# Four masked graph layers on eight cores: transposes by pairs, a new order at the layer boundaries, two more mask products on TensorE

## The chip, the cores and the metric

One Trainium2 chip, all 8 of its cores. Each core computes one of the 8 batch items, and no core talks to another. The metric is the time of the device, in microseconds (us), of the slowest core.

## The reference, cut to what matters

```python
# x: (8, 1024, 128) float32, adj: (1024, 1024), about 0.8% ones, symmetric, with the diagonal
h = relu(layernorm(x)); x = x + L0(h)   # e = (h Ws)(h Wt)^T; softmax(where(adj > 0, e, -9e15)) @ (h Wc)
h = relu(layernorm(x)); x = x + L1(h)   # 4 heads of 32: softmax(mask(Q K^T / sqrt(32))) @ V, @ Wo.T + bo
h = relu(layernorm(x)); x = x + L2(h)   # GAT: v = layernorm((h*gate + shift) W)*gamma + beta
                                        #   e = leaky_relu(s1[i] + s2[j]); elu(softmax(mask(e)) @ v + v)
h = relu(layernorm(x)); x = x + L3(h)   # GAT without norm, residual or elu: softmax(mask(e)) @ (h W)
```

Every layer needs a layer norm of all 1024 rows, keys of all rows, and for each row the sum over all 1024 keys.

## The kernel before, in words

**Tiles and steps.** x lies in SBUF as 8 tiles of 128 rows, in two halves of 4 tiles. Layers 0, 2 and 3 go through 16 steps: half of the queries (512) by one tile of 128 keys. Layer 1 goes through 32 steps: 8 units (half by head), each 4 steps of two key tiles. A step is a score product on TensorE (S2), an exponential on ScalarE (EXP), and three steps later the product with the values (AV).

**The schedule.** make_schedule writes out one list of items by hand. Each engine walks through the whole list and executes its own part of each item, in that order and no other; engines meet at semaphores. So what stands before an item in the list stands before it in the queue of each engine that has a part in both.

**Items that matter here.** LN: statistics of a half, on VectorE (bn_stats and bn_aggr). NR: the normalised rows hn, on VectorE, or on ScalarE for the halves in ACT_ROWS. T: four transposes on TensorE, then the relu into h_t on ScalarE. QK and QL: projection, high part (ScalarE) and low part (VectorE) of queries or keys. S1: a product of 128 queries by 512 keys, whose masked row maximum VectorE then takes; 8 of them make up a unit, and M turns their result into a row. V: values; in layer 2 gate_values on VectorE. G: the same row maximum for the GAT layers. C, CB, CM: the shift of each row, spread to all partitions (CB), or spread with the mask added by an extra product (CM). Z is the exponent on VectorE, ZM adds the mask to it on GpSimd; ZF, for the steps in FUSED, is the exponent with the mask in it, out of the bank that CM filled. WARM and FILL are products whose result nobody reads. DIV, POS, ELU finish a half.

**Banks.** Three PSUM banks (slots 0, 1, 2) rotate over the items in ROTATED, in the order of the list: an item waits until the reader of the item three places before it is done. Items in HELD_BANK stand outside the rotation. In layer 1, slot 2 is shared with the sums of the units: units of even number sum in bank 2, those of odd number in bank 7, and items in slot 2 use whichever of the two is not open. So the first AV of a unit waits for the reader of the last slot 2 item in its bank, and an item in slot 2 waits until the head before has been read out (OUT, four small operations of VectorE).

**Stacked operands.** For layer 1, SyncE copies the high and low parts of keys and queries by DMA into stacked tiles, three DMAs for each of 4 heads and for each of four halves (keys and queries), in one queue. The S1 items of head 3 are the first of them that read the stacked tiles; heads 0 to 2 of the first half read high1 itself.

Of the kernel before, what the change touches and what calls it, by code (L numbers as in the profile page):

```python
# [75 lines left out]
def make_schedule():  # L76
# [94 lines left out]
    for layer in (2, 3):  # L171
        g = [[[("G", layer, hf, t, kh) for t in range(HT)] for kh in range(2)] for hf in range(2)]
        if layer == 2:
            put(("LN", 2, 1), ("WARM", 12), ("NR", 2, 1), ("T", 2, 1), ("WARM", 3), *g[0][0][2:], g[1][0][0], ("V", 2, 1))
            put(("SC", 2, 1), ("SA", 2, 0), ("V2", 0), ("LN2", 1), *g[1][0][1:3], ("WARM", 13), ("SV", 2, 1), ("SB", 2, 1))
            put(("WARM", 13), ("N2", 1), *g[0][1], ("V2", 1), ("C", 2, 0), g[1][0][3], ("CM", 2, 0), ("CB", 2, 0))
        else:
            put(("T", 3, 0), ("WARM", 9), ("ELU", 1), ("LN", 3, 1), ("NR", 3, 1), ("SC", 3, 0), ("V", 3, 0), ("SV", 3, 0))
            put(("T", 3, 1), ("SB", 3, 0), ("VC", 3, 0), *g[0][0][0:3], ("WARM", 2), ("SC", 3, 1), ("SV", 3, 1), ("WARM", 1))
            put(("SB", 3, 1), ("SA", 3, 0), g[0][0][3], ("V", 3, 1), *g[0][1], ("WARM", 2), ("C", 3, 0), g[1][0][0])  # L180
# [15 lines left out]
        ahead[10] = [("DIV", layer, 0, 0), *exponent(10), ("DIV", layer, 0, 1), *exponent(11), *exponent(12)]  # L196
        ahead[11] = [("POS", 0)] * (layer == 2) + exponent(13)
        ahead[12] = exponent(14)
        ahead[13] = [("ELU", 0)] * (layer == 2) + exponent(15)
        ahead[15] = [("LN", 3, 0), ("NR", 3, 0)] * (layer == 2)  # L200
        for s in range(steps + LAG):
# [7 lines left out]
            if s == T:  # L209
                put(("CB", layer, 1))  # L210
# [1322 lines left out]
```

## Time and profile before

| what | us |
|---|---|
| time, median of 3 runs | 219.69 (219.06 to 219.85) |
| time of the profiled execution | 218.77 |
| its span (slowest core, core 6) | 217.0 (cores: 215.6 to 217.0) |
| PE busy | 186.9 (86%) |
| DVE (VectorE) busy | 172.2 (79%) |
| POOL (GpSimd) busy | 127.2 (59%) |
| ACT (ScalarE) busy | 104.8 (48%) |

The span is the time between the first and the last instruction on the slowest core. Layer 0 ends at about 54 us of it, layer 1 at about 139 us, layer 2 at about 180 us. The granted clock of TensorE is full in all slices of the page. Matmul ends are modelled, so the busy share of PE overstates how close it is to its limit. An engine's idle time costs only where something waits for that engine next.

### The profile page before, as it was taken

What the parts mean: (1) busy time and instruction counts of PE and PEld (TensorE: products, weight loads), DVE (VectorE), ACT (ScalarE), POOL (GpSimd) and SP (SyncE); (2) the same over time, 40 slices, a digit from 0 to 9 for tenths busy, and PEclk for the clock granted to TensorE, in tenths of its full rate; (3) what the DMA queues carried; (4) which work ended last, traced back from release to release, by engine and by line L of the source; (5) the groups of instructions that cost most, each with busy time, mean ns of one, the idle gap of its engine ahead of it and who ended that gap; (6) DMA issues with size and microseconds to landing.
All of it is one profiled execution on the core that took longest, in us unless ns stands there. A gap on an engine that the chain in (4) does not pass through costs nothing. (4 is left out here: it accounts for less than half of the span.)

```text
span 217.0 us, 4945 instructions; the slowest of 8 cores (215.6 to 217.0 us)
## 1 busy us (share of the span) xinstructions
PE 186.9 (86%) x1709; PEld 126.2 (58%) x1731; DVE 172.2 (79%) x511; ACT 104.8 (48%) x161; POOL 127.2 (59%) x119
## 2 busy tenths in 40 slices
PE   6768889989999989888989989799998879787693
PEld 6435557658543436444546666556587766576683
DVE  2769994486699679778887887898998988999842
ACT  2175557433326544544555757221365734555461
POOL 3443465270643977878786599045488962038690
PEclk9999999999999999999999999999999999999999
DMA  4999200000111122100000000000000000000001
GB/s 120 250 328 309 40 0 3 3 2 0 33 44 42 44 52 53 37 0 3 3 2 3 0 3 3 0 0 3 2 0 0 3 0 0 6 0 0 24 27 48
DMA packets 8632, 8.08 MB, mean 37 GB/s; under 512 B 2208, under 2 KB 7584, under 8 KB 8608
## 3 DMA queue, kind: packets, MB, share of 16 engines
q1 hardware_dynamic: 8608, 7.76, 12.8%
q8 instruction: 15, 0.25, 0.5%
q14 instruction: 9, 0.07, 0.1%
HBM read 5.65 MB, written 0.52 MB: 28 GB/s over the span
## 5 line engine op out<-in xcount | busy, mean ns | idle before, releaser
L1431 POOL TENSOR_TENSOR p_lo<-p 128x1024 f16<-128x1024 f32 (+1 forms) x36 | 59.6, 1664 | 30.3 <-ACT p L938 30.1
L938 ACT ACTIVATE p<-bank 128x1024 f32<-128x1024 f32 (+1 forms) x48 | 42.2, 882 | 35.1 <-PE bank L663 22.4
L1469 POOL TENSOR_TENSOR p<-p,mask_t 128x512 f32<-128x512 f32 x28 | 32.3, 1180 | 15.7 <-DVE p L1310 15.3
L816 PE MATMUL bank<-v,adj_sb 128*128 128x129 f32 x256 | 35.5, 285 | 5.4 <-ACT adj_sb L968 4.7
L816 PEld LDWEIGHTS bank<-v,adj_sb 128*128 128x128 f32 x256 | 30.9, 191 | 9.8 <-issue 5.5
L1191 DVE CUSTOM_DVE_ANT_0 junk<-bank,mask_a 128x512 bf16<-128x512 f32 x40 | 26.4, 688 | 9.5 <-PE bank L619 8.8
L968 ACT ACTIVATE adj_sb<-p,s_col 128x512 f32<-128x512 f32 x32 | 23.1, 721 | 21.3 <-POOL p L1469 16.3
L1191 DVE CUSTOM_DVE_ANT_0 junk<-bank,mask_a,mx_half 128x512 bf16<-128x512 f32 x40 | 28.6, 748 | 3.4 <-PE bank L619 2.0
L1310 DVE SCALAR_TENSOR_TENSOR p<-adj_sb,s_fall,bank 128x512 f32<-128x512 f32 x28 | 19.8, 742 | 1.1 <-PE bank L799 1.1
L708 PEld LDWEIGHTS bank<-v,p 128*128 128x128 bf16 x256 | 16.4, 97 | 7.1 <-issue 4.8
L708 PE MATMUL bank<-v,p 128*128 128x66 f16 x256 | 18.4, 191 | 2.3 <-DVE p_lo L1197 0.7
L663 PE MATMUL bank<-st_q,st_k 97*128 97x512 f16 x64 | 19.1, 379 | 0.1
L829 PE MATMUL bank<-mask_a,ident_b 128*128 128x512 bf16 x74 | 18.6, 379 | 0.3
L1410 POOL TENSOR_SCALAR var_eps<-mean_var 128x4 f32<-128x4 f32 x8 | 3.4, 422 | 26.2 <-DVE mean_var L1057 26.1
L1197 DVE TENSOR_TENSOR p_lo<-p 128x1024 f16<-128x1024 f32 (+1 forms) x12 | 12.9, 1079 | 7.0 <-ACT p L938 6.6
L710 PE MATMUL bank<-v,p_lo 128*128 128x33 f16 x256 | 17.9, 178 | 0.0
L656 PE MATMUL bank<-mask_t,ident_b 128*128 128x512 bf16 x52 | 16.5, 379 | 1.0 <-issue 0.6
L710 PEld LDWEIGHTS bank<-v,p_lo 128*128 128x128 f16 x256 | 15.5, 96 | 2.6
L619 PE MATMUL bank<-st_k,st_q 96*128 96x512 f16 x40 | 12.0, 378 | 2.4 <-issue 2.4
L681 PE MATMUL bank<-v_flat,p 128*128 128x129 f16 x64 | 11.8, 220 | 1.0 <-ACT p L938 0.7
L829 PEld LDWEIGHTS bank<-mask_a,ident_b 128*128 128x128 bf16 x80 | 7.5, 100 | 7.7 <-issue 1.6
L899 ACT ACTIVATE h_t<-bank 128x512 f32<-128x512 f32 x8 | 4.7, 593 | 14.9 <-PE bank L568 14.9
(156 smaller groups left out, 366.7 us busy)
## 6 DMA issues: line engine op xcount, KB each, us to landing
adj_sb<-in_adj SPq DMA_DIRECT2D x8, 512.0 KB, 10.9
x_sb<-in_x SPq DMA_DIRECT2D x2, 256.0 KB, 4.0
st_k<-high SPq DMA_DIRECT2D x16, 32.0 KB, 1.8
st_q<-high SPq DMA_DIRECT2D x16, 32.0 KB, 1.9
out<-x_sb SPq DMA_DIRECT2D x4, 128.0 KB, 1.8
w_v<-in_v SPq DMA_DIRECT2D x4, 64.0 KB, 6.8
st_k<-low SPq DMA_DIRECT2D x8, 32.0 KB, 1.9
st_q<-low SPq DMA_DIRECT2D x8, 32.0 KB, 1.9
```

The source lines that it names most:

```text
L656: pe.matmul(dst[:, i], ident_b[:], mask_t[:, kt, cols_of(hf)], start=True, stop=False)
L663: last = pe.matmul(dst[:, i], st_k[h][:, tile_cols(kt)], st_q[h][:, cols_of(hf)], start=False, stop=True)
L708: pe.matmul(bank[:, acc1_bank(u), n * width:(n + 1) * width], p_hi[:, at, cols], v1[:, h, kt], start=(kt == 0 and n == 0), stop=False, ski ...
L710: last = pe.matmul(bank[:, acc1_bank(u), n * width:n * width + DH + 1], p_lo[:, at, cols], v1[:, h, kt, 0:DH + 1], start=False, stop=(kt = ...
L816: last = pe.matmul(bank[:, bk, col:col + VW], p_gat[:, gat_step(layer, s) % P_PLACES, tile_cols(n)], values[:, kt], start=first, stop=(kt ...
L829: pe.matmul(bank[:, at], ident_b[:], mask_a[:, 0, 0:HALF], start=True, stop=True)
L938: act.activation(p32[:, at, 0:width], flat, ACT.Exp, scale=scale).then_inc(exp_done, 1)
L968: act.activation(p_gat[:, step % P_PLACES], z[:, step % Z_PLACES], ACT.Exp, bias=s_col[:, kt, 1:2])\
L1191: dve.tensor_tensor_reduce(junk[:, nth("S1", layer, u, t, kh) % WK], bk, mask_a[:, hf * HT + t, cols_of(kh)], 1.0 / SHIFT, least, ALU.add, ...
L1310: dve.scalar_tensor_tensor(out=wait_place(layer, s), in0=d_all[:, hf], scalar=s2_fall[:, kt:kt + 1], in1=bank[:, S2_BANK + hf], op0=ALU.ma ...
L1431: pool.tensor_tensor(p_lo[:, at, cols], p32[:, at, cols], p_hi[:, at, cols], ALU.subtract)\
L1469: pool.tensor_tensor(at, at, mask_t[:, kt, cols_of(hf)], ALU.add).then_inc(zm_pool, 1)
```

## The change

- Between layers 0 and 1: the transposes of half 1 (T) become two items of two tiles (TP), with their relu by pairs, and the key projection of that half is done in two products. Two S1 items stand ahead of FOLD and NR; the two QL items of half 0 stand behind NR. SyncE copies the high parts without waiting for the low ones, in a new order. Of the four WARM groups there (5, 2, 3 and 5 products) 4, 3 and 4 remain.
- Layers 2 and 3, half 1: TP for T; the statistics by pairs; the normalised rows on ScalarE (ACT_ROWS); in layer 2 the values by pairs (VP), too.
- Between layers 1 and 2, the WARM 3 behind the transposes becomes 2; between layers 2 and 3, WARM 2, 1, 2 become 6, 2, 5.
- Steps 8 and 9 of layers 2 and 3 join FUSED: CM, ZF in place of Z and ZM. In layer 3 the spreading of the second half's shift moves behind the AV of the following step.
- Exponent 10 moves ahead of the first DIV, 11 ahead of the second; in layer 2 exponent 15 moves ahead of ELU.
- As QK(1,1,0) is now held, one item fewer rotates ahead of layer 1, and every item of layer 1 moves by one slot.

```diff
-ACT_ROWS = ((2, 0),)
+ACT_ROWS = ((2, 0), (2, 1), (3, 1))
+BY_PAIRS = ((1, 1), (2, 1), (3, 1))
+STATS_BY_PAIRS = ((2, 1), (3, 1))
-FUSED = (0, 1)
+FUSED = (0, 1, 8, 9)
...
-    put(("QK", 1, 1, 0), ("QK", 1, 0, 0), ("LN", 1, 1), ("QL", 1, 1, 0), ("QL", 1, 0, 0), ("V", 1, 0), ("FOLD",), ("WARM", 5, 4))
-    put(("NR", 1, 1), ("T", 1, 1), ("FOLD2",), ("BIAS", 0), *s1(1, 0, 0, 0), ("WARM", 2, 4), ("QK", 1, 1, 1), *s1(1, 0, 1, 0))
-    put(*s1(1, 0, 2, 0), *s1(1, 0, 3, 0), ("V", 1, 1), *s1(1, 0, 0, 1), *s1(1, 0, 1, 1), ("WARM", 3, 3), *s1(1, 0, 2, 1))
-    put(*s1(1, 0, 3, 1), ("WARM", 5, 3), ("M", 1, 0), ("QL", 1, 1, 1), ("VL", 1, 0), ("VL", 1, 1))
+    put(("QK", 1, 1, 0), ("QK", 1, 0, 0), ("LN", 1, 1), ("V", 1, 0), *s1(1, 0, 0, 0), *s1(1, 0, 1, 0), ("FOLD",), ("WARM", 4, 3))
+    put(("NR", 1, 1), ("TP", 1, 1, 0), ("TP", 1, 1, 1), ("FOLD2",), ("BIAS", 0), ("QL", 1, 1, 0), ("QL", 1, 0, 0))
+    put(("QK", 1, 1, 1), *s1(1, 0, 2, 0), *s1(1, 0, 3, 0), ("V", 1, 1), *s1(1, 0, 0, 1), *s1(1, 0, 1, 1), ("WARM", 3, 3), *s1(1, 0, 2, 1))
+    put(*s1(1, 0, 3, 1), ("WARM", 4, 3), ("M", 1, 0), ("QL", 1, 1, 1), ("VL", 1, 0), ("VL", 1, 1))
...
-            put(("LN", 2, 1), ("WARM", 12), ("NR", 2, 1), ("T", 2, 1), ("WARM", 3), *g[0][0][2:], g[1][0][0], ("V", 2, 1))
+            put(("LN", 2, 1), ("WARM", 12), ("NR", 2, 1), ("TP", 2, 1, 0), ("TP", 2, 1, 1), ("WARM", 2), *g[0][0][2:], g[1][0][0],
+                ("VP", 1, 0), ("VP", 1, 1))
...
-            put(("T", 3, 1), ("SB", 3, 0), ("VC", 3, 0), *g[0][0][0:3], ("WARM", 2), ("SC", 3, 1), ("SV", 3, 1), ("WARM", 1))
-            put(("SB", 3, 1), ("SA", 3, 0), g[0][0][3], ("V", 3, 1), *g[0][1], ("WARM", 2), ("C", 3, 0), g[1][0][0])
+            put(("TP", 3, 1, 0), ("TP", 3, 1, 1), ("SB", 3, 0), ("VC", 3, 0), *g[0][0][0:3], ("WARM", 6), ("SC", 3, 1), ("SV", 3, 1), ("WARM", 2))
+            put(("SB", 3, 1), ("SA", 3, 0), g[0][0][3], ("V", 3, 1), *g[0][1], ("WARM", 5), ("C", 3, 0), g[1][0][0])
...
-        ahead[10] = [("DIV", layer, 0, 0), *exponent(10), ("DIV", layer, 0, 1), *exponent(11), *exponent(12)]
+        ahead[10] = [*exponent(10), ("DIV", layer, 0, 0), *exponent(11), ("DIV", layer, 0, 1), *exponent(12)]
-        ahead[13] = [("ELU", 0)] * (layer == 2) + exponent(15)
+        ahead[13] = exponent(15) + [("ELU", 0)] * (layer == 2)
...
-            if s == T:
-                put(("CB", layer, 1))
+            if s == (T if layer == 2 else T + 1):
+                put(("CM", layer, T), ("CB", layer, 1), ("CM", layer, T + 1))
...
-HELD_BANK = {("QK", 0, 1, 0): 3, ("QK", 0, 1, 1): 4, ("T", 1, 0): 5, ("T", 1, 1): 3, ("QK", 1, 1, 1): 4, ("V", 1, 0): 6,
+HELD_BANK = {("QK", 1, 1, 0): 4, ("QK", 0, 1, 0): 3, ("QK", 0, 1, 1): 4, ("T", 1, 0): 5, ("TP", 1, 1, 0): 3, ("TP", 1, 1, 1): 7, ("QK", 1, 1, 1): 4, ("V", 1, 0): 6,
...
-            for h in range(2):
-                stack(1, 0, h)
-                stack(0, 0, h)
-            for h in range(2):
-                stack(1, 1, h)
+            stack_high(1, 0, 0)
+            stack_high(0, 0, 0)
+            stack_low(1, 0, 0)
+            stack_low(0, 0, 0)
+            stack_high(1, 1, 0)
+            stack(1, 0, 1)
+            stack_low(1, 1, 0)
+            stack(0, 0, 1)
+            stack(1, 1, 1)
...
+            def transpose_pair(layer, hf, pair):
+                bk = take("TP", layer, hf, pair)
+                for n in range(2):
+                    t = hf * HT + 2 * pair + n
+                    pe.wait_ge(ln_ready, HT * (nth("NR", layer, hf) - 1) + 2 * pair + n + 1)
+                    last = pe.transpose(bk[:, tile_cols(n)], hn[:, t], ident_f[:])
+                last.then_inc(wk_full, 1)
...
+                if (i, hf) == (1, 1) and layer == 1:
+                    pe.wait_ge(qk_ready, nth("QL", 1, 1, 0))
+                    for pair in range(2):
+                        pe.wait_ge(h_ready, turned(1, 1, pair))
+                        at = slice(pair * 2 * P, (pair + 1) * 2 * P)
+                        last = pe.matmul(bk[:, at], weight[:], h_t[:, HALF + at.start:HALF + at.stop], start=(pair == 0),
+                                         stop=(pair == 1), skip_group_check=True)
```

## Rows read from the trace of the kernel before

**Rows 1.** Windows: stretch, length, busy us (x instructions) of PE, PEld, DVE, ACT, POOL.

```profile
165.00:178.00 13.00, 10.14 (x76) 8.89 (x76) 12.19 (x29) 7.29 (x13) 11.00 (x10) 1.00 0.00 1
```

**Rows 2.** Timeline of DVE between layers 0 and 1: start, us, instruction, idle before.

```profile
54.76 1.25 DVE L1137 SCALAR_TENSOR_TENSOR low<-bank,high 128x512 f16<-128x512 f32 x2
56.32 1.12 DVE L1070 TENSOR_SCALAR hn<-x_sb,mean_var,rstd 128x128 f32<-128x128 f32 x4 [0.31 <-POOL rstd L1412]
58.30 0.69 DVE L1191 CUSTOM_DVE_ANT_0 junk<-bank,mask_a 128x512 bf16<-128x512 f32 x1 [0.87 <-PE bank L619]
...
60.05 0.69 DVE L1191 CUSTOM_DVE_ANT_0 junk<-bank,mask_a 128x512 bf16<-128x512 f32 x1 [1.05 <-PE bank L619]
```

**Rows 3.** Timeline of PE, the same stretch.

```profile
58.64 1.05 PE L579 MATMUL bank<-h_t,w_k 128*128 128x512 f32 x2
...
61.46 0.60 PE L619 MATMUL bank<-high,high 32*128 32x512 f16 x2
```

**Rows 4.** Timeline of SyncE's DMA issues for the stacked operands.

```profile
65.29 0.51 SPq L522 DMA_DIRECT2D st_k<-high  x1
...
79.04 0.59 SPq L522 DMA_DIRECT2D st_q<-low  x1
```

**Rows 5.** The page's DMA issues: count, KB each, median us to landing.

```profile
st_q<-low SPq DMA_DIRECT2D x8, 32.0 KB, 1.9
```

**Rows 6.** Timeline of PE in layer 1: products ahead of which PE had waited.

```profile
72.20 0.19 PE L708 MATMUL bank<-v,p 128*128 128x66 f16 x1 [0.35 <-DVE mx L1191]
...
81.02 0.59 PE L619 MATMUL bank<-st_k,st_q 96*128 96x512 f16 x2 [0.72 <-issue]
...
91.93 0.19 PE L708 MATMUL bank<-v,p 128*128 128x66 f16 x1 [0.36 <-DVE mx_half L1191]
...
102.14 0.59 PE L619 MATMUL bank<-st_k,st_q 96*128 96x512 f16 x2 [0.94 <-issue]
...
111.29 0.38 PE L619 MATMUL bank<-st_k,st_q 96*128 96x512 f16 x1 [0.74 <-issue]
...
129.15 0.19 PE L708 MATMUL bank<-v,p 128*128 128x66 f16 x1 [0.54 <-DVE hn L1173]
```

**Rows 7.** Timeline of DVE in layer 1.

```profile
71.97 0.69 DVE L1191 CUSTOM_DVE_ANT_0 junk<-bank,mask_a 128x512 bf16<-128x512 f32 x1
...
75.28 0.69 DVE L1191 CUSTOM_DVE_ANT_0 junk<-bank,mask_a 128x512 bf16<-128x512 f32 x1 [2.00 <-PE bank L619]
...
92.43 0.29 DVE L1245 TENSOR_TENSOR o<-o_sum,bank 128x128 f32<-128x128 f32 x1
...
129.10 0.49 DVE L1107 TENSOR_TENSOR s_col<-s_part,s_shift 128x8 f32<-128x8 f32 x1
```

**Rows 8.** Timeline of DVE between layers 1 and 2.

```profile
143.52 0.88 DVE L1073 TENSOR_SCALAR hn<-x_sb,mean_var 128x128 f32<-128x128 f32 x4
...
146.73 1.13 DVE L1173 SCALAR_TENSOR_TENSOR hn<-bank,gate,v_flat 128x128 f32<-128x128 f32 x4 [0.50 <-PE bank L590]
```

**Rows 9.** Timeline of ACT: the rows of half 0 of layer 2.

```profile
122.99 1.27 ACT L893 ACTIVATE hn<-x_sb,mean_var 128x128 f32<-128x128 f32 x4
```

**Rows 10.** Timeline of DVE in layer 2, second half.

```profile
164.81 1.41 DVE L1310 SCALAR_TENSOR_TENSOR p<-adj_sb,s_fall,bank 128x512 f32<-128x512 f32 x2 [0.56 <-PE bank L799]
...
172.14 2.47 DVE L1266 SCALAR_TENSOR_TENSOR x_sb<-adj_sb,x_sb 128x256 f32<-128x256 f32 x2
...
178.06 0.17 DVE L1209 RECIPROCAL rec<-bank 128x2 f32<-128x2 f32 x1 [0.68 <-PE bank L816]
```

**Rows 11.** Timeline of PE between layers 2 and 3.

```profile
184.10 0.59 PE L829 MATMUL bank<-mask_a,ident_b 128*128 128x512 bf16 x2
184.62 1.02 PE L754 MATMUL bank<-w_s,h_t 128*128 128x2 f32 x8
```

**Rows 12.** Timeline of DVE and of POOL in layer 3, second half.

```profile
201.77 1.40 DVE L1310 SCALAR_TENSOR_TENSOR p<-adj_sb,s_fall,bank 128x512 f32<-128x512 f32 x2 [0.56 <-PE bank L799]
...
202.60 9.05 POOL L1469 TENSOR_TENSOR p<-p,mask_t 128x512 f32<-128x512 f32 x8 [1.94 <-DVE p L1310]
```

More of the change, by code:

```diff
@@ L569, in transpose_rows, with project_pair @@
                 last.then_inc(wk_full, 1)
+            def transpose_pair(layer, hf, pair):
[5 more added lines that the diff above has]
+                last.then_inc(wk_full, 1)
+            def project_pair(hf, pair):
+                bk = take("VP", hf, pair)
+                pe.wait_ge(h_ready, turned(2, hf, pair))
+                for n in range(2):
+                    last = pe.matmul(bk[:, tile_cols(n)], h_t[:, tile_cols(hf * HT + 2 * pair + n)], w_sb["v2"][:],
+                                     start=(n == 0), stop=(n == 1), skip_group_check=True)
+                last.then_inc(wk_full, 1)
             def project_qk(layer, i, hf):
@@ L587, in project_v @@
                     pe.wait_ge(x_out, nth("OUT", 0, 1))
-                pe.wait_ge(h_ready, nth("T", layer, hf))
+                pe.wait_ge(h_ready, turned(layer, hf))
                 for n in range(HT):
@@ L899, in rectify, with rectify_pair @@
                 act.activation(h_t[:, cols_of(hf)], bk, ACT.Relu, scale=sign).then_inc(h_ready, 1)
+            def rectify_pair(layer, hf, pair):
+                bk = full("TP", layer, hf, pair)
+                at = hf * HALF + pair * 2 * P
+                act.activation(h_t[:, at:at + 2 * P], bk[:, 0:2 * P], ACT.Relu,
+                               scale=-1.0 if (layer, hf) in ACT_ROWS else 1.0).then_inc(h_ready, 1)
             def high_qk(layer, i, hf):
@@ L1051, in norm_stats @@
                 wait_rows(dve, layer, hf)
-                for n in range(HT):
-                    last = dve.bn_stats(stats[:, hf, n], x_sb[:, hf * HT + n])
-                last.then_inc(stat_s, 1)
-                dve.wait_ge(stat_s, nth("LN", layer, hf))
-                for n in range(HT):
-                    last = dve.bn_aggr(mean_var[:, hf, n], stats[:, hf, n])
-                last.then_inc(var_ready, 1)
+                pairs = 2 if (layer, hf) in STATS_BY_PAIRS else 1
+                for pair in range(pairs):
+                    tiles = range(pair * 2, pair * 2 + 2) if pairs == 2 else range(HT)
+                    for n in tiles:
+                        last = dve.bn_stats(stats[:, hf, n], x_sb[:, hf * HT + n])
+                    last.then_inc(stat_s, 1)
+                    dve.wait_ge(stat_s, counted(layer, hf, pair if pairs == 2 else 1))
+                    for n in tiles:
+                        last = dve.bn_aggr(mean_var[:, hf, n], stats[:, hf, n])
+                    last.then_inc(var_ready, 1)
             def norm_rows(layer, hf):
@@ L1065, in norm_rows @@
                 else:
-                    dve.wait_ge(var_ready, nth("LN", layer, hf))
+                    dve.wait_ge(var_ready, counted(layer, hf))
                 for n in range(HT):
@@ L1172, in gate_values, with gate_pair @@
                     t = hf * HT + n
+                    last = dve.scalar_tensor_tensor(out=raw[:, t], in0=bk[:, tile_cols(n)], scalar=gate[:, t:t + 1],
+                                                    in1=shifted[:, t], op0=ALU.mult, op1=ALU.add)
+                last.then_inc(raw_ready, 1)
+            def gate_pair(hf, pair):
+                bk = full("VP", hf, pair)
+                dve.wait_ge(shift_ready, 1)
+                dve.wait_ge(folded, 1)
+                dve.wait_ge(gate_s, hf + 1)
+                for n in range(2):
+                    t = hf * HT + 2 * pair + n
                     last = dve.scalar_tensor_tensor(out=raw[:, t], in0=bk[:, tile_cols(n)], scalar=gate[:, t:t + 1],
```

59 lines of the change are left out of this document (44 added, 15 removed).

## The prediction

> **What bounds the kernel now.** I read the spans of the cores first (one clock everywhere, so core 6 may stand for all), then the busy shares, then the timeline of each engine at the places that the change touches, and last the chain that ended last. Over the span PE is busy 86% and DVE 79%, so neither is full. In layer 1 the order of the queues sets the pace: PE stops for a bank or an operand [rows 6], and DVE then stops for PE, once for 2.00 us [rows 7]. In the second half of layer 2 DVE is nearly full, 12.2 of 13 us [rows 1]. In the second half of layer 3 POOL's eight masked exponents stand back to back, 9.05 us [rows 12], and the last exponential, the last AV and the division hang on them. So there are six places, each priced by what ends last there; as the layers follow one another, the sums add.
>
> **1. Layer 0 to 1: -0.45 us, then eaten.** Today DVE does the low parts (1.25), makes the rows (1.12), and idles 0.87 and 1.05 around its first row maximum [rows 2]. After, both S1 products follow V(1,0), and two maxima (0.69 each, 0.61 apart) fall into the time in which DVE waits for rstd, which is there at about 56.3. NR then starts at about 56.55 instead of 56.32, and the low parts follow it: the first ends at 56.55 + 1.12 + 0.69 = 58.4. The key projection of half 1 waits for that; it started at 58.64 [rows 3]. That is 0.25 us, and one S1 fewer (0.22) stands between it and V(1,1). So the fifth S1 comes at about 61.05 instead of 61.46 [rows 3], and DVE waits for PE there. I take 0.45 for everything up to the first exponential of layer 1. Bounds: 0.25 (the projection alone) and 0.9 (nearly all of the idle 0.87). The relu by pairs costs ACT one instruction more; it is idle there, and without that cover it would cost 0.2 to 0.3.
>
> Two things stand behind it. First, the bank phase: the first AV of unit 0 waits for the last reader in its bank. Today that is the maximum of S1(1,1,3,1), and PE waits 0.35 for it [rows 6]; after, it is S1(1,2,0,0), the next one, which starts at 71.97 [rows 7] and frees its bank some 0.6 later. M(1,1), the scores of step 4 and the next S1 stand behind that AV in PE's queue, and ACT and DVE wait for them: +0.6. Second, the copies. The first S1 of head 3 waits 0.72 [rows 6] for the copy of its low queries, issued at 79.04 [rows 4] and landed 1.9 later [rows 5]. From the moment at which the low keys of half 1 are ready (65.29) to that copy there are 20 issues in 13.75 us, 0.6 to 0.7 each [rows 4]. In the new order there are 21: the stack (0,0,1), three copies, has moved behind that wait, and two copies have moved ahead of it. So the copy lands at -0.45 + 0.63 = +0.18, and PE's own chain, at -0.45 + 0.6 = +0.15, hides behind it. **Layer 1 enters its long stretch at +0.15**, whichever rules. Bounds -0.45 (neither counts) and +0.6 (no gain before them).
>
> **2. The bank phase in the rest of layer 1: +0.3 us.** Unit by unit, from the order of the items. Unit 2: its AV no longer waits for the newest maximum (0.36 [rows 6]), but the very next S1 is in slot 2 and waits for OUT, which ends at 92.72 [rows 7], where two S1 went at 92.38: +0.4. Unit 3: that same wait (0.94 [rows 6]) falls on the second S1, not on the first: DVE gains 0.5, PE 0.2; I take -0.25. Unit 4: the wait of 0.74 [rows 6] falls on M(1,6), and two S1 go ahead of it: -0.35. Unit 6: its first AV waits today for the reader of V(2,0), 0.54 [rows 6]. After, SC(2,0) is in slot 2, so it waits for the second operation of SC, which starts at 129.10 and takes 0.49 [rows 7]: +0.5, and the lows of steps 28 to 31 follow on DVE. Units 1, 5, 7: no reader is late. Sum +0.3; bounds -0.6 (the two gains alone) and +0.9 (the two losses alone).
>
> **3. Layer 1 to 2: -0.65 us.** The rows of half 1 leave DVE (0.88 [rows 8]); the statistics by pairs cost two more starts and one more semaphore, by estimate 0.25. So the three G behind them start 0.63 earlier. ACT needs 1.27 for the rows [rows 9], but makes two of them while DVE still has the second pair, so the values by pairs can start at the old time or sooner, and the wait of 0.50 [rows 8] goes. Then SC is what DVE waits for: it stands behind both VP on PE. I take 0.65, which WARM 13 ahead of SB(2,1) allows too, as it moves with SA. Bounds 0.2 and 1.1 (0.63 + 0.50). TP in place of T is hidden by WARM 12 and 2 around it; uncovered it would cost under 0.2.
>
> **4. Layer 2: -0.4 us.** ZF 8 waits for one product more than Z 8 did (0.22), on top of the 0.56 of today [rows 10]. From there POOL has two masks of 1.13 fewer (9.05 / 8 [rows 12]), so the last exponential could come up to 2.26 earlier; but DVE keeps all of its work, and it idled only 0.68 before the last division [rows 10]. 0.68 - 0.22 = 0.46; I take 0.4. Bounds 0 and, if DVE's operations get shorter, 2.2: the two ELU operations of 256 columns take 2.47 [rows 10] beside POOL's masks, where two of 512 columns with one operand in PSUM take 1.41 [rows 10]. The Trainium skill, SBUF — State Buffer, "Who interferes with whom", says that a DVE instruction with two SBUF inputs and a GpSimd instruction that reads SBUF take turns, each for a whole instruction. That rule speaks against putting ELU behind exponent 15, where it can hold up the last mask: rival D.
>
> **5. Layer 2 to 3: +0.35 us.** DVE gives away another 0.88 but gets little for it: SB(3,0) stands behind the transposes, and the last row by ACT comes at the old time or 0.1 later. Then WARM is 6 products instead of 2 ahead of SC(3,1). They go 0.22 apart (two take 0.59, with an end of 0.38), so SC(3,1) starts at about 184.2 + 6 x 0.22 = 185.5 instead of 184.62 [rows 11]. DVE, which would read it some 0.8 us after its old end, waits about 0.3. The other WARM (2 and 5) end before what follows them is ready. +0.35; bounds -0.1 and +0.6.
>
> **6. Layer 3: -0.6 us.** CM 8 stands where CB stood, with the mask in it before the shift is ready, so ZF 8 starts at 201.77 as Z 8 did [rows 12]. ZF 9 and Z 10 follow at 0.67 each, and POOL's first mask, number 10, starts at about 203.85; it started at 202.60 + 2 x 1.13 = 204.86 [rows 12]. That is 1.0. But a division (0.73 by estimate) stands between Z 10 and 11 and another between 11 and 12, so POOL waits twice for 0.2: -0.6. PE does AV 8 and 9 meanwhile. Bounds -0.3 and -1.0.
>
> **The sum.** +0.15 + 0.3 - 0.65 - 0.4 + 0.35 - 0.6 = -0.85. On the profiled execution, 218.77 (span 217.0), that is 217.9; that execution lies 0.9 below the median of 219.69, so 218.85, and I say 218.9. A half per cent is 1.1 us, about what a measurement of this kernel can tell from no change.
>
> **Rivals.**
> A, the forecast, 218.9, own range 218.0 to 220.0: chance 0.37.
> B, the bank phase costs nothing, and the 0.45 is kept: the waits fall into idle time (0.35 to 0.94 at each opening [rows 6]). -0.45 - 0.65 - 0.4 + 0.35 - 0.6 = -1.75: 217.9. Against it: PE's queue is strict. Chance 0.25.
> C, on the other side: the bank phase decides. An opening now waits for the newest reader at units 0, 4 and 6, and an S1 for OUT at unit 2. A late PE then starves DVE, as it does for 2.00 us after unit 0 [rows 7]. If the four waits (0.6, 0.4, 0.6, 0.5) come one and a quarter times and the gains at units 3 and 4 are not kept, layer 1 loses 2.6 instead of 0.45: 218.85 + 2.15 = 221.0. It decides from 2.4 us on. Chance 0.15.
> D, the tails give little: ELU, which takes 2.47 beside POOL's masks today [rows 10], now stands beside the last one and delays it, so that it ends when it did (4: 0), and 6 gives its bound of 0.3: 0.7 less, 219.55. For it: the 2.47; against: each mask has 1.13 of its own. Chance 0.15. (The page's rule is this rival's.)
> E, DVE is freed together with POOL: the operations with two SBUF inputs shorten, and both tails gain at their bounds, 2.2 and 1.0 instead of 0.4 and 0.6: -3.05, 216.6. Against it: ELU still stands beside masks 14 and 15. Chance 0.08.
>
> **How the numbers follow.** The range, 217.5 to 220.4, holds A, D, most of B and a part of C. Faster by over 0.5% (under 218.6): 0.11 of A, 0.24 of B, all of E: 0.43. Slower (over 220.8): 0.09 of C and 0.03 of A, since a cost that no row shows goes that way: 0.12. The rest, 0.45, is within.
>
> **What would show it.** 1: PE's wait at the first AV near 1 us, and the first S1 of head 3 at about 81.2 (today 81.02). 2: layer 1 ends 0.45 later than today; PE starts its AV of unit 6 after SC. 3: the gates of half 1 start 1 us earlier against the end of layer 1. 4: POOL adds masks 10 to 15 only, and DVE does not idle before the last division. 5: DVE idles over 1 us before its first G of layer 3, and again before SC(3,1). 6: POOL's first mask of the half is number 10, and the end comes 0.6 earlier after the shift. The prediction is wrong if layer 1 ends early, if the tails give back more than DVE's idle time, or if the granted clock drops where a WARM group shrank.

## The result, and the profile after

The changed kernel takes 225.59 us, the median of 4 runs (224.95 to 231.71), where the kernel before took 219.38 beside it (217.89 to 219.85). The ratio is 1.0285, 95% interval 1.0217 to 1.0353: slower by 6 us, where 218.9 was forecast, and outside the range of 217.5 to 220.4. Medians are over all runs; ratios leave out the slow ones (here the 231.71), in which the cores of one die ran longer at a lower clock or the time was over 1.5% above the kernel's fastest. The profiled execution took 225.37 us, its slowest core 223.6.

```profile
core 0: 220.2 us, clock 0.984
core 1: 223.3 us, clock 0.969
...
core 6: 219.9 us, clock 0.984
core 7: 223.6 us, clock 0.967
```

Those are the spans of the cores. The granted clock is no longer full on any of them. To see where the time went I cut each core's trace at the same instructions and took means over the eight cores (us). A division is taken at its first product with the reciprocal:

| stage | before | after | after - before | forecast |
|---|---|---|---|---|
| end of layer 0 to layer 1's first exponential | 13.74 | 18.70 | +4.96 | -0.45 |
| to the first S1 of head 3 | 13.42 | 14.48 | +1.06 | +0.6 |
| to the end of layer 1 | 57.84 | 58.64 | +0.80 | +0.3 |
| to layer 2's first exponential | 17.79 | 17.65 | -0.14 | -0.65 |
| to the last division of layer 2 | 21.74 | 20.42 | -1.32 | -0.4 |
| to layer 3's first exponential | 13.41 | 13.76 | +0.35 | +0.35 |
| to the end | 25.33 | 24.88 | -0.45 | -0.6 |

The sum is +5.26. Core 7 ended 6.6 us later than the slowest core of before; 1.5 of that is from layer 0, where no edit lies, and where its clock fell once (0.50 from 18 to 20 us). That fall is not of the change: it is in the traces of all fifteen experiments too, on one to five of their eight cores, and such a core ends layer 0 at 54.4 to 57.0 us, the others at 51.9 to 53.9. The kept trace of the kernel before has no such core.

Most of the loss is in the first stage. This is PE's timeline there on core 7; a bracket gives the idle time before a row, and what ended it:

```profile
56.41 0.60 PE L679 MATMUL bank<-high,high 32*128 32x512 f16 x2
60.42 0.80 PE L797 MATMUL bank<-w_v,ones_f 128*128 128x128 f32 x2 [3.41 <-DVE low L1214]
61.01 0.43 PE L798 MATMUL bank<-w_a,w_vt 128*128 128x2 f32 x2
61.30 0.56 PE L799 MATMUL bank<-w_s,w_vt 128*128 128x2 f32 x2
61.73 1.87 PE L890 MATMUL bank<-mask_a,ident_b 128*128 128x512 bf16 x4
...
64.58 1.55 PE L634 MATMUL bank<-h_t,w_k 128*128 128x256 f32 x4
```

The item that waits is FOLD, a side task of layer 2, for the bank of the third rotated item before it. In the kernel before that was M(0,1), long read. Now two S1 items stand ahead of FOLD, so the third one before it is QK(1,0,0), and its reader, the low parts, has moved behind the maxima and NR on DVE. (Holding QK(1,1,0) has no part in it: with that item back in the rotation the list gives FOLD the same third one.)

```profile
56.83 0.69 DVE L1280 CUSTOM_DVE_ANT_0 junk<-bank,mask_a 128x512 bf16<-128x512 f32 x1 [0.46 <-PE bank L679]
...
58.06 1.11 DVE L1147 TENSOR_SCALAR hn<-x_sb,mean_var,rstd 128x128 f32<-128x128 f32 x4
59.09 1.28 DVE L1214 SCALAR_TENSOR_TENSOR low<-bank,high 128x512 f16<-128x512 f32 x2
66.49 0.69 DVE L1280 CUSTOM_DVE_ANT_0 junk<-bank,mask_a 128x512 bf16<-128x512 f32 x1 [6.13 <-PE bank L679]
```

DVE came to them as forecast (they answer to [rows 2]), then waited 6.13 us. PE's queue is strict: WARM, both transposes, FOLD2, the key projection and S1 all stood behind FOLD. And while PE waited its clock fell. The windows of core 7 (stretch, length, busy us and instructions of PE, PEld, DVE, ACT, POOL, then PE's granted clock, then DMA):

```profile
56.00:58.00 2.00, 1.01 (x7) 0.43 (x5) 1.54 (x7) 0.82 (x2) 1.27 (x2) 1.00 0.21 54
58.00:60.00 2.00, 0.00 (x0) 0.00 (x0) 2.00 (x8) 0.00 (x0) 0.69 (x1) 0.67 0.08 20
60.00:62.00 2.00, 1.58 (x7) 1.41 (x8) 0.37 (x1) 0.10 (x1) 0.58 (x1) 0.50 0.12 33
62.00:64.00 2.00, 2.00 (x7) 1.15 (x6) 0.00 (x0) 0.31 (x3) 0.00 (x0) 0.50 0.00 0
64.00:66.00 2.00, 2.00 (x9) 1.59 (x7) 0.00 (x0) 0.84 (x3) 0.99 (x2) 0.62 0.00 0
```

0.50 is 1.2 GHz of 2.4. Four WARM products took 1.87 us there, 0.43 apart, where [rows 11] has two in 0.59, 0.22 apart. The other cores show the same between 56 and 66 us. The Trainium skill, TensorE: Matmul & The Clock Gate, "Why this matters for your kernels", names idle gaps between bursts of matmuls as what drops the clock; this trace agrees, with the 3.41 us. Runs below show falls behind shorter waits too, and on one kernel without a wait above 0.5 us.

Further on, the rows that answer to [rows 6] and [rows 12], [rows 8] and [rows 10]: the first AV of unit 0 and of unit 6; then, on DVE, the gates, SC(2,1), the two parts of ELU with POS ahead, and the last division; and POOL's masks of layer 3.

```profile
79.04 0.19 PE L768 MATMUL bank<-v,p 128*128 128x66 f16 x1 [0.96 <-DVE mx_half L1280]
...
137.24 0.19 PE L768 MATMUL bank<-v,p 128*128 128x66 f16 x1 [1.14 <-ACT p L1010]
```

The view names ACT in the last row, but that exponential is of a later step than this AV reads. What the AV waits for is SC's second operation, by its place in the banks:

```profile
136.60 0.49 DVE L1184 TENSOR_TENSOR s_col<-s_part,s_shift 128x8 f32<-128x8 f32 x1
```

It ended at 137.09, 0.15 before the AV; behind a maximum, too, the first AV of unit 0 starts 0.15 after VectorE's end, before and after the change.

```profile
153.74 1.13 DVE L1262 SCALAR_TENSOR_TENSOR hn<-bank,gate,v_flat 128x128 f32<-128x128 f32 x4 [0.22 <-PE bank L618]
154.98 0.17 DVE L1181 TENSOR_TENSOR s_part<-bank,gate 128x8 f32<-128x8 f32 x1
155.18 0.90 DVE L1184 TENSOR_TENSOR s_col<-s_part,s_shift 128x8 f32<-128x8 f32 x1
...
177.74 0.68 DVE L1347 SCALAR_TENSOR_TENSOR x_sb<-adj_sb,x_sb 128x512 f32<-128x512 f32 x1
...
180.32 1.83 DVE L1355 SCALAR_TENSOR_TENSOR x_sb<-adj_sb,x_sb 128x256 f32<-128x256 f32 x2
...
184.72 0.17 DVE L1298 RECIPROCAL rec<-bank 128x2 f32<-128x2 f32 x1 [0.34 <-PE bank L877]
```

```profile
210.97 1.16 POOL L1560 TENSOR_TENSOR p<-p,mask_t 128x512 f32<-128x512 f32 x1 [3.30 <-DVE p L1399]
212.35 1.16 POOL L1560 TENSOR_TENSOR p<-p,mask_t 128x512 f32<-128x512 f32 x1 [0.22 <-DVE p L1399]
213.73 4.50 POOL L1560 TENSOR_TENSOR p<-p,mask_t 128x512 f32<-128x512 f32 x4 [0.22 <-DVE p L1399]
```

### The profile page after: what moved, and what is told of

It is laid out like the page before. It is cut to its first block and busy times, and to the rows that moved or that the text cites. A ratio compares the mean times of both kernels' runs of the same rounds, so it can differ in the third digit from the quotient of the medians.

```text
span 223.6 us, 5020 instructions; the slowest of 8 cores (219.9 to 223.6 us)
## 1 busy us (share of the span) xinstructions
PE 195.6 (87%) x1756; PEld 132.8 (59%) x1756; DVE 170.6 (76%) x503; ACT 107.8 (48%) x172; POOL 121.9 (55%) x115
## 5 line engine op out<-in xcount | busy, mean ns | idle before, releaser
L1560 POOL TENSOR_TENSOR p<-p,mask_t 128x512 f32<-128x512 f32 x24 | 28.0, 1189 | 18.6 <-DVE p L1399 18.3
L890 PE MATMUL bank<-mask_a,ident_b 128*128 128x512 bf16 x83 | 21.2, 391 | 0.0
L716 PE MATMUL bank<-mask_t,ident_b 128*128 128x512 bf16 x64 | 19.5, 386 | 0.0
L1399 DVE SCALAR_TENSOR_TENSOR p<-adj_sb,s_fall,bank 128x512 f32<-128x512 f32 x24 | 17.0, 741 | 0.0
L890 PEld LDWEIGHTS bank<-mask_a,ident_b 128*128 128x128 bf16 x83 | 8.0, 103 | 8.3 <-issue 2.0
L1373 DVE CUSTOM_DVE_ANT_0 junk_g<-bank,mask_a 128x512 bf16<-128x512 f32 x16 | 10.5, 683 | 1.7 <-PE bank L829 1.7
```

The source lines that it names most:

```text
L716: pe.matmul(dst[:, i], ident_b[:], mask_t[:, kt, cols_of(hf)], start=True, stop=False)
L890: pe.matmul(bank[:, at], ident_b[:], mask_a[:, 0, 0:HALF], start=True, stop=True)
L1399: dve.scalar_tensor_tensor(out=wait_place(layer, s), in0=d_all[:, hf], scalar=s2_fall[:, kt:kt + 1], in1=bank[:, S2_BANK + hf], op0=ALU.ma ...
L1560: pool.tensor_tensor(at, at, mask_t[:, kt, cols_of(hf)], ALU.add).then_inc(zm_pool, 1)
```

## The experiments

Fifteen kernels in four sessions; the ratio is always to the kernel before in the same session on the same chip, where it took 221.06, 220.35, 220.20 and 219.86 us. Two versions of the change as a whole come first.

### The old boundary, and only the new one

```diff
 # old boundary: in the changed kernel, the items and copies from QK(1,1,0) to M(1,0) as before
-BY_PAIRS = ((1, 1), (2, 1), (3, 1))
+BY_PAIRS = ((2, 1), (3, 1))
 # only the new one: those of the change in the kernel before, nothing else
-BY_PAIRS = ((1, 1), (2, 1), (3, 1))
+BY_PAIRS = ((1, 1),)
```

> The changed kernel with the boundary between layers 0 and 1 as it was before (order of the list, transposes by four, held banks, order of the copies, WARM groups); all other parts stay, and layer 1 has its old bank phase. Theory W: the rest of the change is worth -1.5 us by the stages of the two traces (-1.3 in layer 2, -0.4 in layer 3, -0.1 and +0.35 at the boundaries): 217.9 (217.3 to 218.6). My prediction's own terms 3 to 6 say -1.3. Rival S: 220 or more.

> The kernel before, with the new boundary between layers 0 and 1 alone (with its copies, held banks and bank phase). Theory W: all of the loss is here: +6.8 us, 226.2 (225.3 to 227.5), clock 0.97 to 0.985. Rival S: below 223. The difference to the kernel before, less the stretch up to the first exponential (+5), is what the copies and the bank phase cost in layer 1: +1.8 by the traces, +0.45 by my prediction.

Measured: 218.84 us, ratio 0.9908 (0.9875 to 0.9941), against 228.71 us, ratio 1.0348 (1.0315 to 1.0380). The whole loss is the boundary's. The other edits gain about 2 us (interval 1.3 to 2.8), and 1.56 by the stages of the table; the forecast at their places was 1.3 (-0.65 - 0.4 + 0.35 - 0.6).

### FOLD in another bank, or WARM in its wait

```diff
-HELD_BANK = {("QK", 1, 1, 0): 4,
+HELD_BANK = {("FOLD",): 5, ("QK", 1, 1, 0): 4,
```

> The changed kernel, with FOLD in held bank 5 instead of a rotating one, so that it no longer waits for the low queries; nothing is left out, and the items of layer 1 move one slot further. Theory W (one wait: FOLD stands behind QL(1,0,0), TensorE idles 3.4 us, and its clock falls for what follows): the wait goes, the granted clock stays above 0.995 on all cores, the stretch from the end of layer 0 to the first exponential of layer 1 falls from 18.7 us to 13.3 (it was 13.7 before the change), and the time comes to 218.3 (217.6 to 219.3). Rival F (the smaller WARM groups let the clock fall, whatever FOLD does): clock still below 0.985, time above 222. Rival S (the cost is spread over the later layers): time above 222 with a full clock.

The first stage took 14.09 us in place of 18.70, with the clock full in it: FOLD's wait was the cause. But FOLD2 now took the slot of QK(1,0,0), and waited 0.87 us for the same reader. And one more held item moved the bank phase again, to the third of its three positions: the first AV of unit 0 waited 1.57 us. There the clock fell on seven of eight cores, which took 15.4 to 18.9 us to head 3's first S1, the eighth 14.19. The median was 227.6 us (221.93 to 229.69), with 221.06 beside it. My expectation of 218.3 missed this second place.

```profile
59.88 0.39 PE L806 MATMUL bank<-w_s,ones_f 128*128 128x6 f32 x2 [0.87 <-DVE low L1214]
...
74.75 0.19 PE L768 MATMUL bank<-v,p 128*128 128x66 f16 x1 [1.57 <-DVE mx_half L1280]
```

```diff
-    ... *s1(1, 0, 1, 0), ("FOLD",), ("WARM", 4, 3))
+    ... *s1(1, 0, 1, 0), ("WARM", 15, 3), ("FOLD",), ("WARM", 4, 3))
```

> The changed kernel with 15 more filling products ahead of FOLD; FOLD still waits. Theory W: the filling products cover the 3.4 us, the clock stays full, but the chain is late by the wait: first exponential 16.7 us after layer 0 (18.7 in the changed kernel), time 223.0 (222.3 to 223.8). So of the 5 us lost ahead of that exponential some 3 are the wait and 2 the clock. Rival F: the clock falls all the same, 225.5. If the wait alone costs nothing and the clock everything: 13.7 us and 219.5.

223.55 us, ratio 1.0112 (1.0084 to 1.0139), and 16.33 us in the first stage on all cores, clock full. So the clock's part of the 18.70 is 2.37 us (18.70 - 16.33). What the wait costs by itself the next run shows. The first AV of unit 0 waited 0.96 us on each core, and the clock fell there on one of eight (four of eight in the changed kernel).

### FOLD and FOLD2 held

```diff
-HELD_BANK = {("QK", 1, 1, 0): 4,
+HELD_BANK = {("FOLD",): 5, ("FOLD2",): 5, ("QK", 1, 1, 0): 4,
 # and V(1,1), next in bank 5:
+                    pe.wait_ge(folded, 2)
```

> The changed kernel with FOLD and FOLD2 both in bank 5, held, instead of in rotated slots (V(1,1), the next to use bank 5, waits for FOLD2's reader). Neither then waits for the low parts of the keys, and the bank phase in layer 1 is that of the kernel before again. Theory W (the new order itself is sound, and the loss came from the slot of FOLD and the clock that fell in that wait): from the end of layer 0 to layer 1's first exponential 13.3 to 13.6 us (before 13.74, after 18.70), clock full between 54 and 84 us, the rest of layer 1 as before, and the whole 2 to 2.5 us under before: ratio 0.989 to 0.991. Rival O (the new order puts the low parts too late whatever the bank): 14.1 us or more to the first exponential, as in the run with FOLD alone held, and a ratio of 0.993 or more.

218.98 us, ratio 0.9935 (0.9906 to 0.9965); the first stage took 13.28 us, 0.46 less than before, which is place 1's 0.45 once the wait is out of the way. The wait's own part is 3.05 us (16.33 - 13.28). Three held items fewer in a rotation of three also put the bank phase back: layer 1 from unit 2 on is that of before to 0.01 us. The projection and the openings on core 6:

```profile
59.79 1.10 PE L634 MATMUL bank<-h_t,w_k 128*128 128x256 f32 x4 [0.20 <-DVE low L1216]
...
73.19 0.19 PE L770 MATMUL bank<-v,p 128*128 128x66 f16 x1 [0.35 <-DVE mx L1282]
82.65 0.59 PE L681 MATMUL bank<-st_k,st_q 96*128 96x512 f16 x2 [1.36 <-DVE mx L1282]
```

The last row is head 3's first S1, [0.72] in [rows 6]. The maximum that the view names ended at 82.20; what came last is the copy of the low queries, issued at 80.68 and landed some 1.9 us later ([rows 5]):

```profile
80.68 0.59 SPq L549 DMA_DIRECT2D st_q<-low  x1
```

From the end of layer 0 that is 25.72 us, where the kernel before issued it after 25.52 ([rows 4]). So the copies did not come earlier, and the stage took 13.96 us on average (13.25 to 14.41 over the cores) and gave the 0.46 back: 27.24 against 27.16 for the two stages. That is "-0.45, then eaten", by the copies.

### The bank phase alone

```diff
 # in the kernel before; T(1,1) goes from bank 3 to 7, the first two WARM groups from 4 to 3, and QK(1,1,1) waits for QL(1,1,0)
-HELD_BANK = {("QK", 0, 1, 0): 3,
+HELD_BANK = {("QK", 1, 1, 0): 4, ("QK", 0, 1, 0): 3,
```

> The kernel before, with one thing of the change: the key projection of half 0 of layer 1 is held in a bank of its own, so that the bank phase of the rotated items in layer 1 becomes that of the changed kernel. The order between the layers stays as before. Theory P (the phase costs what places 1 and 2 of the prediction said): PE waits about 1 us ahead of the first AV of unit 0 in place of 0.35, and from the first S1 of head 3 to the end of layer 1 the stages take 0.3 to 0.4 us more; +0.4 to +1.0 us in all, clock full. Theory K (that opening wait by itself lets the granted clock fall): some cores show half the clock at the opening and take 1 to 1.5 us more there, +1.5 us or more on the slowest core. Rival N (the phase is free, all of the changed kernel's loss is the wait between the layers): within 0.2 us of before.

221.54 us, ratio 1.0055 (1.0025 to 1.0085). The first stage took 13.71 us, so holding QK(1,1,0) costs nothing there. PE waited 0.96 us at unit 0 and 1.15 at unit 6, as in the changed kernel; the second AV started 0.15 behind the second operation of SC. The stage to head 3's first S1 took 0.22 us more, and seven cores 0.41 more from unit 2 to the end of layer 1 (54.06 against 53.65). On the eighth the clock fell at unit 6 and it took 1.5 us more: theory P, with a touch of K. The two stages explain 0.63 of the 1.2 us; the profiled execution also shows the clock down on three cores between layers 2 and 3, at 187 to 193 us, which cost each of them 0.56 and where nothing was edited.

### WARM at the opening; FOLD later

```diff
 # in the version with FOLD alone held
+        if s == LAG:
+            put(("WARM", 6, 7))
         if s >= LAG and not opens:
             put(("AV", 1, s - LAG))
```

> The version with FOLD alone held in bank 5, and 6 WARM products (0.22 us each, 1.3 together) in bank 7 ahead of the first AV of unit 0, where PE had waited 1.57 us and the granted clock fell on seven of eight cores. Theory K (the clock fell because of that wait): clock full everywhere in layer 1, the stage from the first exponential to the first S1 of head 3 about 14.2 us on every core, as on the one core whose clock held (14.2; the others took 15.4 to 18.9), and the whole near 1 us under before (ratio 0.994 to 0.998). Rival Z (the clock falls from the load of the products around, not from the wait): the clock falls with the WARM too, or the stage stays over 15 us. Rival X (WARM itself delays the AV): no drop, but the stage takes 14.6 us or more.

The clock held at the opening: six cores took 14.18 or 14.19 us to head 3's first S1 and spans of 215.3 to 217.8. But on cores 0 and 2 it fell one place earlier, behind FOLD2's wait of 0.86 us, up to which this kernel is the one with FOLD alone held, and core 2 stayed at 0.50 up to 84 us. Median 229.16, ratio 1.0333 (1.0259 to 1.0407). Theory K for the opening; the forecast of the whole missed.

```diff
 # in the changed kernel; FOLD and FOLD2 leave their old places
-    put(... *s1(1, 0, 1, 1), ("WARM", 3, 3), *s1(1, 0, 2, 1))
-    put(*s1(1, 0, 3, 1), ("WARM", 4, 3), ("M", 1, 0), ...
+    put(... *s1(1, 0, 1, 1), ("FOLD",), *s1(1, 0, 2, 1))
+    put(*s1(1, 0, 3, 1), ("FOLD2",), ("WARM", 2, 3), ("M", 1, 0), ...
```

> The changed kernel with FOLD moved to where its bank has long been read (in place of the WARM of three behind S1(1,0,1,1)) and FOLD2 behind S1(1,0,3,1), ahead of a WARM of two; nothing held. The bank phase of layer 1 stays that of the changed kernel. Theory W+P (the order is sound, and what is left of the loss is the phase): 13.3 us to layer 1's first exponential, full clock up to 70 us, then the opening wait of about 1 us at the first AV of unit 0, with the stages behind it as in the run that has the phase alone (18.76, 18.01, 17.3), +0.4 us there, and half the clock at the opening on some of the cores, 1 to 1.5 us each. Ratio 0.993 to 1.000. Rival O: the stage to the first exponential stays over 15 us, as the wait has only moved to another item.

226.79 us (224.95 to 226.94), with 220.20 beside it, a miss. No wait was above 0.5 us up to 66 us, yet with the WARM groups of 3 and 4 cut to 0 and 2 the clock fell on all eight cores at 63 to 66 us, on seven of them until 79 to 83. Whether the fewer products did it, or the new places of FOLD and FOLD2, was not separated. Core 0:

```profile
62.00:64.00 2.00, 2.00 (x16) 1.44 (x15) 1.69 (x7) 0.60 (x1) 0.00 (x0) 1.00 0.13 33
64.00:66.00 2.00, 1.52 (x7) 0.51 (x6) 2.00 (x7) 0.58 (x4) 0.40 (x2) 0.94 0.20 49
66.00:68.00 2.00, 1.96 (x8) 0.61 (x9) 2.00 (x4) 0.59 (x1) 2.00 (x2) 0.50 0.08 21
```

### V2(0) behind ROOT2(1)

```diff
 # in the version with the old boundary
-            put(("SC", 2, 1), ("SA", 2, 0), ("V2", 0), ("LN2", 1),
+            put(("SC", 2, 1), ("SA", 2, 0), ("LN2", 1), ("V2", 0),
```

> The version with the kernel before's boundary between layers 0 and 1 and everything else of the change, and one edit more: POOL's product V2(0) stands behind ROOT2(1) instead of ahead of it. In the version without the edit the second operation of SC(2,1) on DVE (two operands in SBUF, 128x8) took 0.91 us instead of 0.17 and ended with POOL's 1.27 us product. Theory I (the two engines exclude each other there, and that ate the gain forecast for layer 1 to 2): the operation takes 0.17 to 0.2 us again, and the stage from layer 1's end to the first exponential of layer 2 falls from 17.65 to 16.9 to 17.0 us; the whole 0.7 us under the version without the edit. Rival Q (the stage is bound by PE's WARM 13 and the wait for s_h, not by DVE): the operation is short but the stage stays at 17.5 or more. Rival V (V2(0) is now late for the first AV): the stage to the first exponential is short but the next one is 0.5 or more longer.

The operation took 0.17 us again, the stage 16.91 instead of 17.65, and the next one did not change: theory I. Ratio 0.9895 (0.9854 to 0.9935), 218.28 us; against the 0.9908 without the edit that is within the intervals, so the 0.7 us is read from the stage alone. In the changed kernel the operation ended (155.18 + 0.90 = 156.08) with POOL's, 154.79 + 1.26 = 156.05:

```profile
154.79 1.26 POOL L1553 TENSOR_TENSOR v<-scaled,w_beta 128x512 f32<-128x512 f32 x1
```

### ELU first again

```diff
 # in the version with the old boundary
-        ahead[13] = exponent(15) + [("ELU", 0)] * (layer == 2)
+        ahead[13] = [("ELU", 0)] * (layer == 2) + exponent(15)
```

> The version with the old boundary between layers 0 and 1 and the rest of the change, with one thing undone: in layer 2 ELU of half 0 stands ahead of exponent 15 again. Rival D of the prediction said that ELU behind the last exponent holds up the last mask. Theory R (ELU's operations are long only as long as POOL's masks run beside them, and the order of the last exponent matters little, as the masks before it are POOL's bound): the stage to the division within 0.2 us of 12.71. Theory S (the order matters: with ELU first the last exponent and its mask come late): ELU's two operations take 2.2 us or more again, DVE idles over 0.6 us before the division, and the stage takes 13.2 to 13.6 us. Rival D proper (ELU behind it costs): the stage takes less than 12.5 us.

From the shift of half 1 to the division it took 0.87 us more (13.58 against 12.71); ELU took 2.48 and DVE idled 0.69 before the division: theory S. Median 219.37, ratio 0.9952 (0.9926 to 0.9978). Place 4's stage is still 0.45 shorter than before in this run.

```profile
172.73 0.69 DVE L1348 SCALAR_TENSOR_TENSOR x_sb<-adj_sb,x_sb 128x512 f32<-128x512 f32 x1
174.65 2.48 DVE L1356 SCALAR_TENSOR_TENSOR x_sb<-adj_sb,x_sb 128x256 f32<-128x256 f32 x2
180.58 0.17 DVE L1299 RECIPROCAL rec<-bank 128x2 f32<-128x2 f32 x1 [0.69 <-PE bank L878]
```

### Layer 2 to 3: WARM or bank

```diff
 # with V2(0) moved, and the old boundary (first) or FOLD and FOLD2 held (second)
-            put(... *g[0][0][0:3], ("WARM", 6), ("SC", 3, 1), ("SV", 3, 1), ("WARM", 2))
+            put(... *g[0][0][0:3], ("WARM", 2), ("SC", 3, 1), ("SV", 3, 1), ("WARM", 1))
 # and 2 in place of 5 ahead of C(3,0)
```

> The version with the old boundary between layers 0 and 1 and V2(0) behind ROOT2(1), and one edit more: between layers 2 and 3 the WARM groups are 2, 1 and 2 products again, as in the kernel before, in place of 6, 2 and 5. Theory (place 5 of the prediction: the six products hold up SC(3,1)): the stage from layer 2's division to layer 3's first exponential falls from 13.76 to 13.3 to 13.5 us, clock full there, 0.3 us under the version without the edit. Rival K (the products were holding the clock): the granted clock falls somewhere between 180 and 200 us on some core and the stage takes 14 us or more.

> The changed kernel with FOLD and FOLD2 held in bank 5, V2(0) behind ROOT2(1) and the WARM groups of 2, 1 and 2. If the three add up: 13.28 us to layer 1's first exponential, 16.9 in layer 1 to 2, 13.4 in layer 2 to 3, and from the end of layer 0 to the end 160.6 us (before 163.3, FOLD and FOLD2 held alone 161.8): 2.5 to 3 us under before, ratio 0.986 to 0.989. Rival: the 0.46 us won at the first boundary is given back at the first S1 of head 3, where the copies are late, so that it is no better than the version with the old boundary.

217.54 us, ratio 0.9870 (0.9850 to 0.9890), and 217.49, ratio 0.9862 (0.9839 to 0.9886). But the stage stayed at 13.76 us on the five cores of each whose clock held, and took 14.2 to 14.3 on the three where it fell at 182 to 188 us. So taking the products away did not give the 0.35 back. The row shows what holds SC(3,1) without them (core 7 of the first run):

```profile
184.60 1.05 PE L816 MATMUL bank<-w_s,h_t 128*128 128x2 f32 x8 [0.95 <-ACT v L993]
```

SC(3,1) waits for ACT's reader of V(3,0): two TP items where one T stood, so the third one before it is another. In the changed kernel itself the two holds end together. The six products start at 190.51 and take 1.46, that reader ends at 192.01, and SC(3,1) starts at 192.06:

```profile
190.51 1.46 PE L890 MATMUL bank<-mask_a,ident_b 128*128 128x512 bf16 x6
192.06 1.05 PE L815 MATMUL bank<-w_s,h_t 128*128 128x2 f32 x8
```

```diff
 # all three with FOLD and FOLD2 held and V2(0) moved; WARM groups of 6, 2 and 5 products; of 2, 1 and 2; of 3, 4 and 5
 # the last two also, in HELD_BANK:
+             ("TP", 3, 1, 0): 3, ("SB", 2, 0): 4, ("SB", 2, 1): 7,
```

> The changed kernel with FOLD and FOLD2 held in bank 5 and V2(0) behind ROOT2(1); the WARM groups between layers 2 and 3 stay at 6, 2 and 5. Theory (the larger groups cost nothing of their own there, since SC(3,1) waits anyway): 13.76 us from layer 2's division to layer 3's first exponential on all eight cores, clock full between 180 and 190 us, where the versions with 2, 1 and 2 lost it on three cores. Ratio 0.984 to 0.989, as good as the version with 2, 1 and 2 or up to 0.5 us better. Rival: 0.3 us or more worse, if the groups do hold the chain up.

> The version with FOLD and FOLD2 held, V2(0) behind ROOT2(1) and WARM groups of 2, 1 and 2, and one edit more: the first transposed pair of layer 3, half 1, is held in bank 3, so that SC(3,1) takes the slot of SC(3,0) again (as in the kernel before) and not that of V(3,0), whose reader is ACT's 1.14 us product with rstd; PE had waited 0.95 us for it. Theory B (that bank is what costs 0.35 us in this stage, not the WARM groups, as the prediction had it): the stage takes 13.3 to 13.45 us and the clock stays full on all cores. Rival W (the products): 13.7 us or more on cores with a full clock.

> As the run with the transposed pair in bank 3, with WARM groups of 3, 4 and 5 products instead of 2, 1 and 2. Theory B with the clock in mind: 13.4 to 13.6 us and full clock on all cores; if the bank alone keeps the clock full, this is 0 to 0.2 us worse than the smaller groups. Ratio 0.982 to 0.988.

Six products: 13.77 us and full clock on all cores, 217.80 us, ratio 0.9894 (0.9853 to 0.9935). With the pair in bank 3: 13.16 us on all cores, 0.60 less, with either set of groups and a full clock. 217.07 us, ratio 0.9868 (0.9837 to 0.9900), and 216.85, ratio 0.9865 (0.9832 to 0.9898): theory B, and more than it said. The last is 3 us under the kernel before. The 0.60 is read from the stage; the ratios of these kernels and of the two with 2, 1 and 2 products above (0.9862 to 0.9870) cannot be told apart. Six products with the pair in bank 3 were not run.

## Why the prediction was wrong

**Place 1, the step that failed.** "The low parts follow it", that is NR, and behind them I counted one item only, the key projection of half 1. FOLD hangs on them too, by the bank that it takes now that two S1 items stand ahead of it. I followed the rotation through the units of layer 1, where holding QK(1,1,0) turns it by one, but not through the items at the boundary, where the new order turns it. The forecast was -0.45; the runs showed +4.96 in that stage. Of the 5.42 us between 13.28 (neither) and 18.70 (both), 3.05 are the wait and 2.37 the clock. The clock was in the list of what would make the prediction wrong, for a WARM group that shrank, but no rival had it, and none had FOLD. With the wait out of the way the rest of place 1 held: -0.46, given back at the copies, and in the changed kernel the forecast wait at unit 0 (about 1 us; 0.96).

**Place 1's second half and place 2.** +1.06 where +0.6 was forecast, since the clock fell again at unit 0 on four cores; the other four took 0.48 more than before, and the phase alone cost 0.22. From there +0.40 with the clock held (forecast +0.3), and +0.80 in all with two cores at half clock at unit 6. From each unit's first exponential to the next one's, on core 5 against core 6 of before: unit 0 +0.61 (forecast +0.6), unit 2 +0.44 (+0.4), unit 3 -0.22 (-0.25), unit 4 -0.41 (-0.35), unit 6 +0.61 (+0.5), units 5 and 7 within 0.01; unit 1 holds the wait for the copies, which differs from core to core. So the mechanism was right, opening by opening; its waits cost clock as well as time, 1.5 us for a core each time it fell at an opening, and that term was missing. Rival C, that the phase decides, is not borne out: alone it gives a ratio of 1.0055.

**Place 3: -0.65 forecast, -0.14 measured.** The gates did start 1.08 us earlier against the end of layer 1 (6.89 us behind it, 7.97 before). Then SC's second operation took 0.90 us for 0.17, beside POOL's product, which in the kernel before was at its end by then. Moving that product gave 0.74 back (17.65 to 16.91), and the stage was then 0.88 shorter than before, 0.23 more than forecast. The rule that I weighed for place 4 was this one's: the Trainium skill, SBUF — State Buffer, "Who interferes with whom". Trace and run agree with it here.

**Place 4: -0.4 forecast, -1.32 measured.** The tail gave back more than DVE's idle time of 0.68, one of the signs of being wrong. I said that DVE keeps all of its work. It does, but not its durations: POS took 0.68 us, where the kernel before had 1.21, and ELU 1.83, where it had 2.47 [rows 10]. Together 1.17 us of DVE; its idle time before the division fell by 0.34 (0.68 to 0.34), and ZF 8 waited 0.23 more, as forecast. POOL gave little for it: the four masks beside POS and ELU took 5.25 us on core 7, where the four of before took 5.13 and four in layer 3 take 4.50. These are the rows of before:

```profile
169.69 1.21 DVE L1258 SCALAR_TENSOR_TENSOR x_sb<-adj_sb,x_sb 128x512 f32<-128x512 f32 x1
169.20 5.13 POOL L1469 TENSOR_TENSOR p<-p,mask_t 128x512 f32<-128x512 f32 x4 [0.17 <-DVE p L1310]
```

The order of ELU and exponent 15 is worth 0.87 of the 1.32, so rival D had the sign wrong, and without that edit the stage would have been near the forecast (-0.45). Rival E, DVE freed together with POOL, had the nearest mechanism, though its 2.2 was as far off as the 0.4.

**Place 5: size right, in part by luck.** +0.35 as forecast, but SC(3,1) was held twice, by the six products that I had priced and by its bank, which I had not. The bank is enough for the whole of it (13.76 with two products, 13.16 without the bank's wait); whether the six products alone are was not run. And the stage without either is 0.25 under before (13.16 against 13.41), a gain that I had put at nothing. It is place 1's error once more: I did not ask whose slot an item takes after an item was split ahead of it.

**Place 6: right.** POOL's first mask was number 10 and started 2.75 us after the shift (3.64 before), with two waits of 0.22 between the next ones; -0.45 against -0.6.

That the clock falls in the waits of 0.9 to 1.6 us at the openings on some cores and not on others is shown; what sets which core is not settled. A filling of the opening at unit 6 was not tried.

## What to carry to other kernels

When banks or buffers rotate by position in a list, list for every item around an edit whose slot it takes afterwards and where that reader now stands in its queue, side tasks included: moving, holding, splitting or adding an item changes whose slot the next ones take, and holding as many as the rotation is long leaves those behind them where they were. A wait of TensorE had two prices here, its length and what the lower clock then added; fill it or take it away before counting gains. For an edit that moves VectorE work with two operands in SBUF, look at what GpSimd runs at that moment, as the same instruction may cost 0.17 or 0.90 us.

## What the runs showed that was not expected

- The granted clock fell to 0.50 behind a single wait of 0.86 us on two of eight cores (none of eight in another kernel with it), behind one of 0.96 on none, one, three or four of eight, behind one of 1.57 on seven of eight, and without any wait above 0.5 us where seven WARM products had become two and FOLD had moved (all eight cores). Cores with the same rows differed in it.
- Once low, it stayed low for 2 to 8 us in the changed kernel, but for 14 to 17 us on seven cores of the run with FOLD later, and for over 20 us (60 to 84) on core 2 of the run with WARM at the opening, where the trace shows PE busy all of that time.
- In layer 0, which no run edited, the clock fell at 16 to 19 us on 41 of the 136 cores traced, and those end the layer about 2.1 us later (55.07 against 52.94 on average). As the slowest core sets the time, nearly every time here holds such a core, also of the kernel before: in 57 of its 59 runs beside the experiments at least one core has a mean clock under 0.995.
- Of two instructions that exclude each other, the first to start kept its duration in both cases read: POS, started at 177.74 ahead of POOL's mask at 177.90, took 0.68; POOL's product, started 0.4 us ahead of SC's operation, took 1.26, and SC's 0.90.
